# Eight unread products between the last slots' matmuls, and one pair of transposes moved ahead of a quarter layer, in a DLRM tower

## The diff under test

A helper issues products of the weights `wg` with themselves into bank 0 of PSUM, a region that nothing reads afterwards before it is overwritten. Four are put ahead of the wait of `products(N-2)` in slot N+2, three ahead of block 2's `turn_out` in slot N+3, and one ahead of the wait of `products(N-1)` in slot N+3. Separately, the last block's `turn_tiles(LAST, 0)` (two transposes) goes ahead of the last quarter of block 2's first layer instead of behind it. The helper's wait on `qe_done` holds once the last window's `rows_by_gram` is through, long before slot N+2.

```diff
         @block.tensor
         def _(pe):
+            def keep_clock(times):
+
+                pe.wait_ge(qe_done, N)
+                for _ in range(times):
+                    nc.tensor.matmul(ps[:, 0, 0:E], wg[:, :], wg[:, :], start=True, stop=True)
+
...
                 if 0 <= n - 2 < N:
                     mix_rows(n - 2)
                 if n == N + 3:
+                    keep_clock(3)
                     turn_out(LAST - 1)
...
                 if k is not None:
                     second_layer(k, 1).then_inc(m2_done, 1)
+                if n == N + 2:
+                    keep_clock(4)
+                if n == N + 3:
+                    keep_clock(1)
                 if 0 <= n - 4 < N:
                     products_copied(n - 4)
...
             first_layer(LAST - 1, 2)
+            turn_tiles(LAST, 0)
             first_layer(LAST - 1, 3).then_inc(m1_done, 1)
-            turn_tiles(LAST, 0)
             turn_tiles(LAST, 1)
             turn_five(LAST)
             out_of_last()
```

## The program it belongs to

```python
e = stack([tbl_f[ids[:, f]] for f in range(26)], axis=1)          # 512 x 26 x 64
x = layer_norm(dense @ Wd.T, gd, bd)                              # 512 x 128
y = layer_norm(einsum('bnd,ed->bne', e, Ws), gs, bs)              # 512 x 26 x 128
y = layer_norm(einsum('bne,pn->bep', y, Wsi), gsi, bsi)           # 512 x 128 x 32
T = concatenate([x[:, None, :], swapaxes(y, 1, 2)], axis=1)       # 512 x 33 x 128
Z = einsum('bnd,bmd->bnm', T, T)[:, TRIL_I, TRIL_J]               # 512 x 528
z = layer_norm(Z @ Wl.T, gl, bl) * (arange(512) < 384)
h = relu(concatenate([z, dense], axis=1) @ W_top1 + b_top1)       # 512 x 512
h = relu(h @ W_top2 + b_top2)                                     # 512 x 256
return h @ W_top3                                                 # 512 x 1
```

## Baseline

| | |
|---|---|
| median of three runs | 172.18 us (171.03 to 173.03) |
| profiled execution: its time, its span | 171.4 us, 169.6 us |
| granted TensorE clock over the span | 0.99 |
| PE busy | 153.1 us, 90% |
| PEld (weight loads, beside PE) | 118.7 us, 70% |
| DVE busy | 114.3 us, 67% |
| ACT busy | 98.9 us, 58% |
| POOL busy (gathers, end before the last slots) | 99.2 us, 59% |
| chain that ended last | PE 47%, POOL 24%, issue 9%, DVE 7%, ACT 6%, DMA 5% |

### Its profile

The page is one execution under the profiler, slowest core; times in us unless marked ns, Lnnn a source line. Parts: engine busy times, 40 slices in busy tenths (PEclk is TensorE's granted clock), DMA queues, the critical chain, the costliest instruction groups (busy, mean ns, idle before and its releaser), DMA issues.

```text
span 169.6 us, 5248 instructions
## 1 busy us (share of the span) xinstructions
PE 153.1 (90%) x2147; PEld 118.7 (70%) x2147; DVE 114.3 (67%) x317; ACT 98.9 (58%) x291; POOL 99.2 (59%) x108
## 2 busy tenths in 40 slices
PE   7469988899999969998999999989979999499995
PEld 5157555567767757775798787668978876389983
DVE  3254954778888898648859788397768956953510
ACT  3200536878879767745875685469457947523231
POOL 3777777777777777777777777777777300000000
PEclk9999999999999999999999999999999999969999
DMA  5931281116511111111111111111111100000000
GB/s 110 308 88 23 43 323 27 31 24 191 183 25 27 31 27 28 30 27 30 28 24 39 23 35 23 27 31 27 34 24 27 23 4 0 6 2 4 0 0 0
DMA packets 6380, 8.29 MB, mean 49 GB/s; under 512 B 3154, under 2 KB 4051, under 8 KB 6228
## 3 DMA queue, kind: packets, MB, share of 16 engines
q0 software_dynamic: 3328, 3.41, 10.3%
q1 hardware_dynamic: 2740, 4.37, 7.8%
q10 hardware_dynamic: 288, 0.17, 0.6%
HBM read 7.95 MB, written 0.00 MB: 47 GB/s over the span
## 4 chain that ended last, share of the span: by engine, by line
PE 47%; POOL 24%; issue 9%; DVE 7%; ACT 6%; DMA 5%; POOLq 1%; DVEq 0%; ACTq 0%
POOL emb L283 24%; PE ps L853 5%; PE ps L821 5%; PE ps L839 5%; PE ps L1039 5%; PE ps L879 3%; DMA const_sb<-in_consts 3%; PE ps L970 3%; PE ps L1056 3%; PE ps L1020 2%; PE ps L810 2%; PE ps L1002 2%; DMA emb<-in_tables,idx 2%; PE ps L910 2%; PE ps L984 2%
## 5 line engine op out<-in xcount | busy, mean ns | idle before, releaser
L283 POOL DMA_INDIRECT emb<-in_tables,idx x104 | 99.0, 952 | 33.8 <-issue 30.5
L640 ACT ACTIVATE vsq<-ps 128x512 f32<-128x512 f32 x32 | 19.2, 600 | 14.5 <-PE ps L853 13.8
L839 PE MATMUL ps<-mix,es 128*64 128x64 f32 (+5 forms) x320 | 25.3, 280 | 0.0
L414 DVE TENSOR_REDUCE ss<-vsq 128x16 f32<-128x512 f32 x32 | 21.6, 676 | 4.9 <-ACT vsq L640 4.7
L839 PEld LDWEIGHTS ps<-mix,es 128*64 128x64 f32 x320 | 19.9, 136 | 5.3 <-issue 0.8
L853 PE MATMUL ps<-u,wg 64*128 64x128 f32 x256 | 22.9, 297 | 0.1
L821 PE MATMUL ps<-gram,et 128*128 128x128 f32 (+1 forms) x112 | 20.2, 298 | 1.9 <-ACT et L624 1.4
L424 DVE TENSOR_TENSOR T<-ps,r 128x512 f32<-128x512 f32 x32 | 21.8, 681 | 0.1
L390 DVE TENSOR_TENSOR qe<-ps,emb 128x256 f32<-128x256 f32 (+2 forms) x32 | 11.9, 371 | 14.3 <-PE ps L821 13.9
L879 PEld LDWEIGHTS ps<-T 128*32 128x32 f32 x1024 | 12.0, 110 | 12.2 <-issue 12.0
L853 PEld LDWEIGHTS ps<-u,wg 64*128 64x128 f32 x256 | 16.8, 186 | 4.0 <-issue 0.9
(11 more groups left out here) (135 smaller groups left out, 218.4 us busy)
## 6 DMA issues: line engine op xcount, KB each, us to landing
emb<-in_tables,idx POOLq DMA_INDIRECT x104, 2.5
wl_sb<-in_wlt SPq DMA_DIRECT2D x1, 1280.0 KB, 5.8
w_sb<-in_w SPq DMA_DIRECT2D x2, 512.0 KB, 5.2
w_sb<-in_w SPq DMA_DIRECT2D x1, 768.0 KB
dn<-in_dense_t SPq DMA_DIRECT2D x1, 512.0 KB, 4.1
wsi_sb<-in_wsi_rows SPq DMA_DIRECT2D x1, 208.0 KB, 4.7
hot_sb<-in_hot SPq DMA_DIRECT2D x1, 160.0 KB
wd_sb<-in_wdt SPq DMA_DIRECT2D x1, 128.0 KB, 5.3
```

Source lines behind the costliest of these rows:

```text
L283: nc.gpsimd.indirect_dma_start(emb[:, c % NBUF, t, :], None, tables, bass.IndirectOffsetOnAxis(ap=idx[:, at:at + 1], axis=0),).then_inc(ga ...
L414: nc.vector.tensor_reduce(ss[:, m % 2, :], vsq[:, m % 2, :].rearrange("p (s q) -> p s q", s=WIN), AX.X, ALU.add).then_inc(ss_ok, 1)
L640: nc.scalar.activation(vsq[:, m % 2, :].rearrange("p (h c) -> p h c", h=2), vp[m % 2], ACT.Square).then_inc(sq_ok, 1)
L839: last = nc.tensor.matmul(up[D * h:D * h + D, PROJ * s0:PROJ * (s0 + ns)], es[:, c % 2, t, :], mix[:, t, at:at + ns, :].rearrange("p b q - ...
```

## On the chip

Faster: a run takes 0.58% less time than it did.

| | before | after |
|---|---|---|
| median | 171.35 us (169.59 to 173.03) | 169.99 us (169.05 to 170.74) |
| ratio | | 0.9942, 95% interval 0.992 to 0.9963 |
| profiled execution: time, span | 171.4 us, 169.6 us | 170.21 us, 168.4 us |

Both medians are of 22 executions. They differ by 1.36 us, 0.8%; the ratio says 0.6%, and leaves out the six executions of the kernel before that lie more than 1.5% over its fastest.

A forecast was written before the change was run, and what follows sets the result against it. From 149.12 us to past 160 us TensorE was taken to bound the kernel. Clock -1.63 us, products +0.05, move 0: a gain of 1.6 us, from 172.18 to 170.6 us, range 169.6 to 172.3 us.

The forecast's parts named there:

- The clock was worth 1.63 us: Block 2's first layer: 24 records take 4.57 us at half clock, against 2.94 us in the last block's; gain 1.63 us.
- The products fit their gaps: Ahead of block 2's first layer: eight unread products barely fit TensorE's three gaps, charged 0 to 0.1 us for late start.
- The work has to be where TensorE was idle: Thin 4 us stretch before block 2's first layer, TensorE busy 2.34 us: products fill it, leaving well under 1 us idle.
- the chance of 75%: Block 2's first layer: chance of about 75% that the clock holds once the products fill the stretch ahead.
- put off into the tail: After block 2's first layer: low clock only moves to the equally TensorE-bound tail, nothing won, late starts remain; no chance given.
- The moved transposes were worth nothing: Last block's two transposes, moved ahead of block 2's last first-layer quarter: no new wait, worth about nothing alone, 0 us.
- The size of the whole: Whole kernel: -1.63 us for the clock, +0.05 for the products, 0 for the move; gain 1.6 us, 0.9%.
- The time itself: Whole kernel: 170.6 us from 172.18 us, range 169.6 to 172.3 us; chance of faster by over 1% 0.43.
- a median of three, 172.18 us: Starting time of the kernel before, from which the 1.6 us gain was taken; its runs spread over 2 us.

## Review

### Why the prediction was right, and where its size was off

**The main cause.** Eight products whose result nobody reads keep TensorE busy where it used to wait for DVE; the granted clock stays at 1.00 (2.4 GHz), and block 2's first layer with what follows it takes 3.72 us up to the last block's output products instead of 5.36. That is the gain of 1.64 us seen in the traces. With the products alone the kernel took 169.7 us and this distance was the same (3.73 us); with the moved transposes alone it took 171.6 us, against 171.3 us of the kernel before, with 5.34 us over this distance and a clock of 0.62 over 150 to 154 us.

**The clock was worth 1.63 us: right, wherever the half clock was seen.** This was read from two layers of equal size in one trace, 24 records in 4.57 us and in 2.94 us. The layer of 4.57 us took 2.94 us in the run with the products alone. The price came from a layer that met the half clock and one that did not, in the same kernel. That TensorE's recent activity sets its clock, at one of two levels, is also what the Trainium skill says (TensorE: Matmul & The Clock Gate, Part 1, "What's actually happening"); the traces agree, with 1.00 and 0.50.

**The products fit their gaps: right.** Four, three and one were to take 0.98, 0.73 and 0.24 us in gaps of 1.03, 0.87 and 0.39 us, at a cost of 0 to 0.1 us. The cost was 0.00: 4.86 us from the last `to_channels` to the layer, before and after. With twice as many the layer started 1.33 us later at the same full clock, and the kernel took 171.0 us, so they are free only as long as the engine that TensorE waits for ends later than they do.

**The work has to be where TensorE was idle: right.** The prediction meant the change to fill the stretch of short gaps ahead of the layer. With the same eight products placed together 3 us or more ahead of the first gap, the clock fell again (0.65 over 152 to 156 us) and the kernel took 174.1 us. How much must be filled was not known ahead, and the chance of 75% reflected that. The clock held in all four profiled kernels that had products in the gaps; one of them had only three products, and took 169.9 us. Nor was the low clock put off into the tail, the other thing to fear: in the kernel after it was 1.00 over 150 to 168 us.

**The moved transposes were worth nothing: right.** Their input was ready at 151.40 us and they began at 151.69 us, so they found no new wait. With the eight products in place, the distance from the layer to the output products was the same with and without the move, to 0.01 us.

**The size of the whole: the step that was off.** A gain of 1.6 us was forecast; the medians differ by 1.36 us, and the ratio of 0.9942 makes it 1.0 us (0.6 to 1.4 by its interval). The sum took the half clock as present in every execution of the kernel before. What was measured speaks against that: its executions spread from 169.59 to 173.03 us, with four of 22 below 170 us, where those of the kernel after lie (169.05 to 170.74 us). One of its executions, at 169.92 us, had a mean granted clock of 1.00, which leaves no room for 3.4 us at 0.50, since that alone would make it 0.99, as in the first profile of this kernel.

The traces say more. In every profiled execution, the time less the start of the last `to_channels` takes one of two values, the run with twice as many products (26.83 us) set aside: 27.12 to 27.17 us in the four with the half clock in block 2's first layer (171.40 - 144.26 = 27.14 in the kernel before), 25.48 to 25.55 us in the three without (170.21 - 144.72 = 25.49 in the kernel after). So what varies beside the clock in these traces lies ahead of that point, and the seven whose program is the same up to it reach it within 1.1 us of each other (143.94 to 145.02 us). An execution of the kernel before at 169.59 us would need a start at 142.45 us with the half clock, and at 144.1 us without it. So the kernel before seems to escape now and then; this is inferred, and no profile of such an execution was had.

That the number of matmuls that meet the slow clock differs from run to run of one kernel is said in the Trainium skill (TensorE: Matmul & The Clock Gate, Part 1, "What's actually happening"), there of the first matmuls of a kernel. Early in the traces here it differs too: the clock over 7 to 15 us was 0.57 in the execution with the products alone, and 1.00 in those of the kernels before and after, of equal program there.

What makes the slowest executions of the kernel before is open: the latest start seen and the half clock give 145.02 + 27.14 = 172.16 us, and they took 172.6 to 173.0 us. In a list of 25 more executions of this kernel, those over 172 us have mean clocks of 0.95 to 0.97, so they have more of the half clock, but no trace shows where, nor that it costs them time.

**The time itself.** 170.6 us was forecast and 169.99 us measured, inside the range. Two errors stand behind it and partly cancel: the sum began at a median of three, 172.18 us, where 22 executions gave 171.35 us, 0.83 us lower; and the gain was 0.22 us less than forecast. That the time came out so near is in part luck.

### What to carry to other kernels

When one group of matmuls takes longer per record than an equal group elsewhere in the same trace, read the granted clock of its stretch and what the engine did just before; the difference of the two groups is what a steady clock would be worth, if TensorE bounds that stretch. Here unread products bought it for nothing where each batch was shorter than its gap; over that they were paid for, and 3 us ahead of the gaps they didn't help. Where the clock differs from execution to execution, weigh the price by how often it falls.

### What the hardware showed beyond that

- The clock fell though no single gap of TensorE was longer than 1.03 us. From 145 to 149 us there were only short gaps, three transposes of 0.55 us together, and pair products of 0.46 us.
- A stretch of 4 us placed by eye tells little: from 146 to 150 us TensorE was busy for 2.34 us before, and the clock fell at its end; with three products it was 2.38 us, and it held. One microsecond earlier, 145 to 149 us, the two differ clearly: 1.47 us, by the next row, against 2.80 us.

```profile
145.00:149.00 4.00, 1.47 (x67) 1.06 (x67) 3.05 (x7) 2.35 (x8) 0.00 (x0) 1.00 0.03 8
```

- A half clock where TensorE doesn't set the pace cost nothing that shows. The kernel after had one between 56 and 64 us, in the profiled execution that took 170.21 us, and its executions of 169.79 and 169.76 us had mean clocks of 1.00 and 0.97. In the chain of waits GpSimd's gathers follow one another there; they were busy for 5.91 and 6.12 us in the two stretches of 8 us below, without and with the half clock:

```profile
48.00:56.00 8.00, 6.51 (x150) 4.96 (x146) 6.54 (x18) 6.50 (x20) 5.91 (x7) 1.00 0.15 27
56.00:64.00 8.00, 7.08 (x110) 5.65 (x100) 6.78 (x17) 4.69 (x15) 6.12 (x7) 0.79 0.15 28
```

  The execution with the products alone, 169.89 us, had more of it: 0.57 over 7 to 15 us, the next row, and 0.79 over 64 to 72 us. Its last `to_channels` still began at 144.34 us, against 144.26 us in the execution of the kernel before, whose clock was 1.00 up to 149 us.

```profile
7.00:15.00 8.00, 6.48 (x23) 5.39 (x24) 3.67 (x14) 0.65 (x3) 6.17 (x7) 0.57 0.41 118
```
